# K and Q of an attention block as three products of float32r halves in place of one f32 product

## The chip, the cores and the metric

One Trainium2 chip, all 8 of its cores (two dies, cores 0 to 3 and 4 to 7). Each core runs the same program on two of the 16 batches; nothing is exchanged between the cores. The metric is the time of one execution in microseconds (us) of the slowest core. Lower is better.

## What is computed

The reference is a transformer block: a cross attention whose keys and values are a given context with the newly projected keys and values put at its end, and a feed-forward network with 4-bit weights and low-rank additions.

```python
def attention(x, mask, k_cache, v_cache, Wq, bq, Wk, bk, Wv, bv):   # x is layernormed, 16 x 112 x 512
    Q = einsum('bqe,fe->bqf', x, Wq) + bq
    K_new = einsum('bqe,fe->bqf', x, Wk) + bk
    V_new = einsum('bqe,fe->bqf', x, Wv) + bv
    K = dynamic_update_slice(k_cache, K_new, (0, 375 - 112, 0))     # 375 keys
    V = dynamic_update_slice(v_cache, V_new, (0, 375 - 112, 0))
    scores = einsum('bqe,bke->bqk', Q, K) / sqrt(512) + mask
    return einsum('bqk,bke->bqe', softmax(scores), V)

x = x + attention(layernorm(x), ...)
x = x + ffn(layernorm(x), ...)   # relu(x1 @ w_up + b_up + x1 @ a_up @ b_up') @ w_down + ..., hidden size 2048
```

All arrays are f32 (the quantised weights int32). The change touches Q and K_new alone.

## The kernel before

All is written out by hand: each engine has one list of instructions, and semaphores order them between engines. P = 128 partitions, a core has NB = 2 batches of S = 112 rows, T = 224 rows together; E = 512 features are KT = 4 chunks of 128.

**Queues.** SyncE (SP) issues every transfer in one fixed order (lines 258 to 290): x of both batches, Wk in four transfers of 256 KB (line 261), Wq in two of 512 KB (line 262, helper `load_halves`, line 229), the biases `cols`, the context keys, the mask, Wv, and so on to the eight pairs of quantised FFN weights (`load_q`, line 250). `load_q(4)` and `load_q(6)` wait for work that still reads the memory that they overwrite.

**Layernorm and transposes.** VectorE (DVE) takes the statistics of x (lines 583 to 586), GpSimd the inverse root (line 305), and DVE writes `x_norm` in two halves of 256 columns a batch (line 589, `ln_apply`, line 465). TensorE (PE) transposes each half as soon as it is there (`x_transpose`, line 678), two transposes a half, with the results of a batch in two PSUM banks. ScalarE (ACT) copies three of these halves to `xT` (`xt_copy`, lines 317 to 321), DVE the fourth (line 591). Between the transposes stand matmuls on zeros (`keep_clock`, line 672; the counts are in `WARM`, line 49), which only keep PE at work.

**K and Q.** K is the first product (lines 823 to 832): for each chunk k and each of 4 feature tiles f, one f32 matmul with 128x128 weights from `wk` and the 224 columns of `xT`. PE waits for three copies of `xT` ahead of k = 0, for the fourth ahead of k = 2, and for each chunk of `wk`. Each f32 matmul is two instructions in the profile, so K has 32 and so has Q. Q (lines 833 to 842) takes `wq` unscaled and `x_scaled`, a copy of xT times 1/sqrt(512) that ACT makes (line 397). ACT also makes the float32r high half of xT (`x_split[0]`, line 398) and DVE the low half (line 596); only V_new uses these.

**After K and Q.** ACT adds the bias and rounds the result to a float32r high half (`k_copy`, line 323, `q_copy`, line 328), DVE takes the rest as a low half (`k_low`, line 468, `q_low`, line 479). Scores (`score`, line 686), V_new (`v_product`, line 699) and the second half of the FFN (lines 773 and 799) are already three products of such halves: high x high, high x low, low x high. Then follow softmax, the product with V (line 728), the second layernorm, and the FFN with 16 hidden tiles: up (line 765 as f32 for the first tiles, line 773 as halves from tile 6), the low-rank additions (lines 782 and 791) and down (line 799).

**Memory.** `wk`, `wq` and `wv_raw` stand ahead of the eight FFN pairs; high halves of V's weights and of K lie in pairs whose transfers come late.

## Time and profile before

| | |
|---|---|
| median of 3 executions | 111.62 us (111.36 to 111.96) |
| the profiled execution's own time | 111.75 us |
| its span on the slowest core, core 2 | 110.0 us |
| spans of the other cores | 108.5 to 109.8 us |
| busy in that span: PE, PE weight loads, DVE, ACT, POOL | 94%, 78%, 64%, 41%, 3% |
| share of PE in the chain of work that ended last | 88% |
| DMA: moved, mean | 18.32 MB, 167 GB/s |

Times in rows are microseconds from the span's start unless marked ns. A row of a timeline or of a group names line, engine, operation, what it writes <- what it reads, its shape and its count. The duration of a matmul is modelled and overlaps the next one, so the rate of PE is read from the start of one stretch to that of the next (the chain of waits gives it), not from the mean of one instruction. "PEld" is a weight load, "SPq" SyncE's queue issuing a transfer. The clock is the one that was granted to TensorE, as a share of 2.4 GHz.

### The profile page before, as it was taken

What the parts mean: (1) busy time and instruction counts of PE and PEld (TensorE: products, weight loads), DVE (VectorE), ACT (ScalarE), POOL (GpSimd) and SP (SyncE); (2) the same over time, 40 slices, a digit from 0 to 9 for tenths busy, and PEclk for the clock granted to TensorE, in tenths of its full rate; (3) what the DMA queues carried; (4) which work ended last, traced back from release to release, by engine and by line L of the source; (5) the groups of instructions that cost most, each with busy time, mean ns of one, the idle gap of its engine ahead of it and who ended that gap; (6) DMA issues with size and microseconds to landing.
All of it is one profiled execution on the core that took longest, in us unless ns stands there. A gap on an engine that the chain in (4) does not pass through costs nothing.

```text
span 110.0 us, 1397 instructions; the slowest of 8 cores (108.5 to 110.0 us)
## 1 busy us (share of the span) xinstructions
PE 103.1 (94%) x520; PEld 86.0 (78%) x520; DVE 70.0 (64%) x120; ACT 45.6 (41%) x88; POOL 3.5 (3%) x14
## 2 busy tenths in 40 slices
PE   5967999999999998999999999999999999999960
PEld 2337999988886475969898899889998899888730
DVE  0570076249732179788999999898989947331250
ACT  4036063376241003267937391928346633222200
POOL 3230000000000010100000000000000000000000
PEclk9999988888888888888888888888888888888888
DMA  3999999989999999999996300000000000000014
GB/s 86 153 218 326 358 325 261 250 215 247 286 300 276 336 384 358 287 320 349 367 359 264 146 16 0 0 6 0 0 0 0 0 0 6 0 0 0 0 33 134
DMA packets 7446, 18.32 MB, mean 167 GB/s; under 512 B 752, under 2 KB 2256, under 8 KB 7312
## 3 DMA queue, kind: packets, MB, share of 16 engines
q1 hardware_dynamic: 7440, 18.24, 54.2%
q8 instruction: 4, 0.07, 0.2%
q14 instruction: 2, 0.02, 0.0%
HBM read 17.78 MB, written 0.46 MB: 166 GB/s over the span
## 4 chain that ended last, share of the span: by engine, by line
PE 88%; DMA 7%; SPq 1%; DVE 1%; issue 0%; ACT 0%
PE ps L799 23%; PE ps L773 14%; PE ps L765 7%; PE ps L839 7%; DMA wk<-in_w_qkv 7%; PE ps L829 6%; PE ps L708 6%; PE ps L728 6%; PE ps L694 4%; PE ps L746 4%; PE ps L791 3%; PE ps L675 2%; PE ps L754 2%; PE ps L782 2%; PE ps L737 1%; SPq L259 1%
## 5 line engine op out<-in xcount | busy, mean ns | idle before, releaser
L799 PE MATMUL ps<-w_hi,hidT 128*112 128x512 f32 x64 | 25.0, 434 | 0.0
L373 ACT ACTIVATE w_hi<-w_real 128x1024 fp32r<-128x1024 f32 (+1 forms) x16 | 14.3, 897 | 8.8 <-DVE w_real L551 8.6
L558 DVE TENSOR_TENSOR w_lo<-w_real,w_hi 128x1024 fp32r<-128x1024 f32 (+1 forms) x16 | 16.3, 1023 | 2.2 <-ACT w_hi L373 2.1
L773 PE MATMUL ps<-z_split,w_hi 128*128 128x224 f32 x80 | 16.3, 302 | 0.0
L773 PEld LDWEIGHTS ps<-z_split,w_hi 128*128 128x128 f32 x80 | 15.1, 223 | 1.0
L799 PEld LDWEIGHTS ps<-w_hi,hidT 128*112 128x112 f32 x64 | 13.0, 202 | 3.0
L799 PE MATMUL ps<-w_lo,hidT 128*112 128x512 f32 x32 | 13.9, 434 | 0.0
L382 ACT ACTIVATE hidT<-ps,cols_sb 128x224 fp32r<-128x224 f32 x16 | 7.1, 441 | 15.2 <-PE ps L782 15.2
L773 PE MATMUL ps<-z_split,w_lo 128*128 128x224 f32 x40 | 12.2, 305 | 0.0
L541 DVE SCALAR_TENSOR_TENSOR w_real<-q_raw,scale_up_sb 128x512 f32<-128x512 int32 x16 | 10.9, 687 | 0.0
L564 DVE TENSOR_TENSOR hidT<-hid_raw,hidT 128x224 fp32r<-128x224 f32 x16 | 6.2, 390 | 7.1 <-ACT hid_raw L383 7.0
L551 DVE SCALAR_TENSOR_TENSOR w_real<-q_raw,scale_down_sb 128x1024 f32<-128x1024 int32 x8 | 9.8, 1220 | 0.0
L773 PEld LDWEIGHTS ps<-z_split,w_lo 128*128 128x128 f32 x40 | 9.0, 224 | 0.0
L675 PE MATMUL ps<-zeros 128*128 128x512 bf16 x22 | 7.6, 490 | 1.1 <-POOL zeros L295 1.1
L765 PE MATMUL ps<-zT,w_real 128*128 128x224 f32 x32 | 8.1, 404 | 0.0
L839 PE MATMUL ps<-x_scaled,wq 128*128 128x224 f32 x32 | 7.5, 404 | 0.0
L829 PE MATMUL ps<-xT,wk 128*128 128x224 f32 x32 | 6.7, 370 | 0.8 <-DMA wk<-in_w_qkv 0.8
L765 PEld LDWEIGHTS ps<-zT,w_real 128*128 128x128 f32 x32 | 7.0, 222 | 0.5
L839 PEld LDWEIGHTS ps<-x_scaled,wq 128*128 128x128 f32 x32 | 7.1, 223 | 0.2
L799 PEld LDWEIGHTS ps<-w_lo,hidT 128*112 128x112 f32 x32 | 6.5, 202 | 1.0
L829 PEld LDWEIGHTS ps<-xT,wk 128*128 128x128 f32 x32 | 6.2, 198 | 1.2 <-ACT xT L319 1.2
L383 ACT ACTIVATE hid_raw<-ps,cols_sb 128x224 f32<-128x224 f32 x16 | 7.0, 440 | 0.0
(84 smaller groups left out, 131.8 us busy)
## 6 DMA issues: line engine op xcount, KB each, us to landing
q_raw<-in_q_up_down SPq DMA_DIRECT2D x7, 1024.0 KB, 22.0
k_raw<-in_ctx_k SPq DMA_DIRECT2D x2, 528.0 KB, 11.7
wk<-in_w_qkv SPq DMA_DIRECT2D x4, 256.0 KB, 7.5
wq<-in_w_qkv SPq DMA_DIRECT2D x2, 512.0 KB, 9.3
wv_raw<-in_w_qkv SPq DMA_DIRECT2D x2, 512.0 KB, 11.4
v<-in_ctx_v SPq DMA_DIRECT2D x2, 512.0 KB, 11.8
q_raw<-in_q_up_down SPq DMA_DIRECT2D x2, 512.0 KB, 14.1
lora_raw<-in_lora SPq DMA_DIRECT2D x1, 1024.0 KB, 19.5
```

What stands on the lines that cost most here:

```text
L373: act.activation(w_part(0, n, part), w_real(n)[:, part, :], ACT.Copy).then_inc(w_hi, 1)
L382: act.activation(hidT[0][:, slot, :], ps[:, HID[slot], 0:T], ACT.Relu, bias=bias)
L383: act.activation(hid_raw[:, slot, :], ps[:, HID[slot], 0:T], ACT.Relu, bias=bias).then_inc(hid_hi, 1)
L541: dve.scalar_tensor_tensor(w_real(n)[:, 0, :].rearrange("p (k h) -> p k h", k=KT), q_raw(n)[:, 0, :].rearrange("p (k h) -> p k h", k=KT), ...
L551: dve.scalar_tensor_tensor(real[:, :, 1, :], raw_tile[:, :, 1, :], -ZERO_POINT, scale_down_sb[:].unsqueeze(1).broadcast_to([P, 2, E]), ALU ...
L558: dve.tensor_tensor(w_part(1, n, part), w_real(n)[:, part, :], raw(w_part(0, n, part)), ALU.subtract).then_inc(w_lo, 1)
L675: pe.matmul(ps[:, bank, :], zeros[:, 0:P // 2].bitcast(BF16), zeros[:].bitcast(BF16), start=True, stop=True)
L765: pe.matmul(ps[:, HID[n % HID_SLOTS], 0:T], w_real(n)[:, 0, k * P:(k + 1) * P], zT[:, k, :], start=(k == 0), stop=False)
L773: pe.matmul(ps[:, HID[n % HID_SLOTS], 0:T], w_part(a, n, 0)[:, k * P:(k + 1) * P], z_split[b][:, k, :], start=(k == 0 and (a, b) == PASSES ...
L799: mm = pe.matmul(ps[0:S, ACC[b], :], hidT[a][:, n % HID_SLOTS, rows_of(b)], w_part(c, n, 1), start=(n == 0 and (a, c) == PASSES[0]), stop= ...
L829: mm = pe.matmul(ps[:, K_NEW[f], 0:T], wk[:, k, f * P:(f + 1) * P], xT[:, k, :], start=(k == 0), stop=(k == KT - 1))
L839: mm = pe.matmul(ps[:, Q[f], 0:T], wq[:, k, f * P:(f + 1) * P], x_scaled[:, k, :], start=(k == 0), stop=(k == KT - 1))
```

## The change

xT is made once, as two float32r halves `xT[0]` (ACT, `x_high`, one copy of 448 columns a batch out of PSUM) and `xT[1]` (DVE, `x_low`, PSUM less the high half). The weights of K and Q are split chunk by chunk as they arrive: ACT writes the high half of 512 columns (`w_high`; the factor 1/sqrt(512) goes into Wq here), DVE the low half over the raw one. The new helper `project` runs 3 matmuls for each k and f: 48 for K and 48 for Q. Layernorm is applied, and a batch transposed, in one piece. Wq comes in four transfers of 256 KB. High halves of Wk and Wq lie in FFN pairs 3 and 7, so their loads wait for `kproj` and `qproj`. `WARM` has two zero matmuls after each batch's transposes in place of one. V_new, the scores and all that follows are as before.

```diff
-WARM = (12, 1, 1, 6, 0, 2)
+WARM = (12, 2, 2, 6, 0, 2)
 NP = HT // 2
 HID_SLOTS = 4
 WHOLE = 6
...
-        xT = m.sb("xT", [P, KT, T], F32)
+        xT = [m.sb(f"xT{h}", [P, KT, T], F32R) for h in range(2)]
...
-        over_hid = Map(m.at)
         hid_raw = m.sb("hid_raw", [P, HID_SLOTS, T], F32)
         hidT = [m.sb(f"hidT{h}", [P, HID_SLOTS, T], F32R) for h in range(2)]
-        x_scaled = over_hid.sb("x_scaled", [P, KT, T], F32)
-        x_split = [over_hid.sb(f"x_split{h}", [P, KT, T], F32R) for h in range(2)]
...
-        wk, wq = (m.sb(name, [P, KT, E], F32) for name in ("wk", "wq"))
-        wv_raw, wv_low_tile = m.shared(("wv_raw", "wv_lo"), [P, KT, E], (F32, F32R))
         pair_bytes = 4 * 4 * E
-        late = m.at + 4 * pair_bytes
-        kT = [Map(late).sb("kT0", [P, NB, KT, KPAD], F32R), k_low_tile]
-        wv = [Map(late + 2 * pair_bytes).sb("wv_hi", [P, KT, E], F32R), wv_low_tile]
+        pairs_at = m.at + 3 * 4 * KT * E
+
+        def projection(name, pair):
+
+            raw_tile, low = m.shared((f"{name}_raw", f"{name}_lo"), [P, KT, E], (F32, F32R))
+            return raw_tile, [Map(pairs_at + pair * pair_bytes).sb(f"{name}_hi", [P, KT, E], F32R), low]
+
+        wk_raw, wk = projection("wk", 3)
+        wq_raw, wq = projection("wq", 7)
+        wv_raw, wv = projection("wv", 6)
+        kT = [Map(pairs_at + 4 * pair_bytes).sb("kT0", [P, NB, KT, KPAD], F32R), k_low_tile]
+        assert m.at == pairs_at
...
-        X_T, AV, Z_T = ((0, 6), (1, 7)), ((0, 2), (1, 3)), ((2, 0), (3, 1))
+        X_T, AV, Z_T = (0, 1), ((0, 2), (1, 3)), ((2, 0), (3, 1))
...
-        s_wq = [sem(f"s_wq{i}") for i in range(2)]
+        s_wq = [sem(f"s_wq{k}") for k in range(KT)]
...
             def load_q(i):
-                if i == 4:
+                if i == 3:
+                    sp.wait_ge(kproj, KT)
+                elif i == 4:
                     sp.wait_ge(scored, NB)
                 elif i == 6:
                     sp.wait_ge(vproj, NB)
+                elif i == 7:
+                    sp.wait_ge(qproj, KT)
                 sp.dma_start(pairs[i][0][:].rearrange("p n w e -> p n (w e)"),
                              q_up_down[2 * i:2 * i + 2].rearrange("n p w e -> p n (w e)")).then_inc(s_q[i], 16)
 
...
-                sp.dma_start(wk[:, k, :], w_qkv[0, :, k * E:(k + 1) * E]).then_inc(s_wk[k], 16)
-            load_halves(wq, 1, s_wq)
+                sp.dma_start(wk_raw[:, k, :], w_qkv[0, :, k * E:(k + 1) * E]).then_inc(s_wk[k], 16)
+            for k in range(KT):
+                sp.dma_start(wq_raw[:, k, :], w_qkv[1, :, k * E:(k + 1) * E]).then_inc(s_wq[k], 16)
...
-            def xt_copy(b, half):
-                act.wait_ge(xt_t, 2 * b + half + 1)
-                act.activation(xT[:, k_of(half), rows_of(b)],
-                               ps[:, X_T[b][half], 0:KT // 2 * S].rearrange("p (k s) -> p k s", k=KT // 2),
-                               ACT.Copy).then_inc(xt_copied, 1)
+            def x_high(b):
+                act.wait_ge(xt_t, b + 1)
+                act.activation(xT[0][:, :, rows_of(b)],
+                               ps[:, X_T[b], 0:KT * S].rearrange("p (k s) -> p k s", k=KT), ACT.Copy).then_inc(x_hi, 1)
+
+            def w_high(k, loaded, stage, split, scale, done):
+                act.wait_ge(loaded[k], 16)
+                act.activation(split[0][:, k, :], stage[:, k, :], ACT.Copy, scale=scale).then_inc(done, 1)
 
...
-            xt_copy(0, 0)
-            xt_copy(0, 1)
-            xt_copy(1, 0)
-            act.wait_ge(xt_copied, 3)
-            act.wait_ge(x1_copied, 1)
-            act.activation(flat(x_scaled[:]), flat(xT[:]), ACT.Copy, scale=SCALE).then_inc(x_scale_done, 1)
-            act.activation(flat(x_split[0][:]), flat(xT[:]), ACT.Copy).then_inc(x_hi, 1)
+            x_high(0)
+            x_high(1)
+            for k in range(KT):
+                w_high(k, s_wk, wk_raw, wk, 1.0, wk_hi)
+            for k in range(KT):
+                w_high(k, s_wq, wq_raw, wq, SCALE, wq_hi)
...
+            def x_low(b):
+                dve.wait_ge(x_hi, b + 1)
+                dve.tensor_tensor(xT[1][:, :, rows_of(b)],
+                                  ps[:, X_T[b], 0:KT * S].rearrange("p (k s) -> p k s", k=KT),
+                                  raw(xT[0][:, :, rows_of(b)]), ALU.subtract).then_inc(x_lo, 1)
+
...
             for b in range(NB):
-                for half in range(2):
-                    ln_apply(b, x_norm[0:S, b, cols_of(half)], x_in[0:S, b, cols_of(half)])
-            dve.wait_ge(xt_t, 2 * NB)
-            dve.tensor_copy(xT[:, k_of(1), rows_of(1)],
-                            ps[:, X_T[1][1], 0:KT // 2 * S].rearrange("p (k s) -> p k s", k=KT // 2)).then_inc(x1_copied, 1)
+                ln_apply(b, x_norm[0:S, b, :], x_in[0:S, b, :])
+            for b in range(NB):
+                x_low(b)
+            for k in range(KT):
+                dve.wait_ge(wk_hi, k + 1)
+                dve.tensor_tensor(wk[1][:, k, :], wk_raw[:, k, :], raw(wk[0][:, k, :]), ALU.subtract).then_inc(wk_lo, 1)
+            for k in range(KT):
+                dve.wait_ge(wq_hi, k + 1)
+                dve.scalar_tensor_tensor(wq[1][:, k, :], wq_raw[:, k, :], SCALE, raw(wq[0][:, k, :]),
+                                         ALU.mult, ALU.subtract).then_inc(wq_lo, 1)
             dve.wait_ge(s_cols, 16)
             dve.tensor_scalar(bq_scaled[:], cols_sb[:, COL_BQ:COL_BQ + KT], SCALE, None, ALU.mult).then_inc(bq_ready, 1)
-            dve.wait_ge(x_hi, 1)
-            dve.tensor_tensor(flat(x_split[1][:]), flat(xT[:]), raw(flat(x_split[0][:])), ALU.subtract).then_inc(x_lo, 1)
...
-            def x_transpose(b, half):
-                pe.wait_ge(norm, 2 * b + half + 1)
-                for k in range(KT // 2):
-                    at = half * E // 2 + k * P
-                    last = pe.transpose(ps[:, X_T[b][half], k * S:(k + 1) * S], x_norm[0:S, b, at:at + P],
+            def x_transpose(b):
+                pe.wait_ge(norm, b + 1)
+                for k in range(KT):
+                    last = pe.transpose(ps[:, X_T[b], k * S:(k + 1) * S], x_norm[0:S, b, k * P:(k + 1) * P],
                                         ident[0:S, 0:S])
                 last.then_inc(xt_t, 1)
+
+            def project(banks, w, high, low, done):
+
+
+                for k in range(KT):
+                    order = [(i, j, f) for i, j in PASSES for f in range(KT)]
+                    if k == KT - 1:
+                        order = [(i, j, f) for f in range(KT) for i, j in PASSES]
+                    pe.wait_ge(high, k + 1)
+                    for i, j, f in order:
+                        if (i, j, f) == (1, 0, 0):
+                            pe.wait_ge(low, k + 1)
+                        elif (i, j, f) == (0, 1, 0):
+                            pe.wait_ge(x_lo, NB)
+                        mm = pe.matmul(ps[:, banks[f], 0:T], w[i][:, k, f * P:(f + 1) * P], xT[j][:, k, :],
+                                       start=(k == 0 and (i, j) == PASSES[0]),
+                                       stop=(k == KT - 1 and (i, j) == PASSES[-1]))
+                        if k == KT - 1 and (i, j) == PASSES[-1]:
+                            mm.then_inc(done, 1)
 
...
             def v_product(b):
                 for half in range(2):
                     if b == 0:
-                        pe.wait_ge(x_lo, 1)
                         pe.wait_ge(wv_hi, half + 1)
                     for i, j in KEY_PASSES:
                         if b == 0 and j == 1:
                             pe.wait_ge(wv_lo, half + 1)
                         for k in (2 * half, 2 * half + 1):
-                            mm = pe.matmul(ps[0:S, V_NEW[b], :], x_split[i][:, k, rows_of(b)], wv[j][:, k, :],
+                            mm = pe.matmul(ps[0:S, V_NEW[b], :], xT[i][:, k, rows_of(b)], wv[j][:, k, :],
                                            start=(k == 0 and (i, j) == KEY_PASSES[0]),
                                            stop=(k == KT - 1 and (i, j) == KEY_PASSES[-1]))
...
-            for half in range(2):
-                x_transpose(0, half)
+            x_transpose(0)
             keep_clock(WARM[1])
-            for half in range(2):
-                x_transpose(1, half)
+            x_transpose(1)
             keep_clock(WARM[2])
-
-
-            pe.wait_ge(xt_copied, 3)
-            for k in range(KT):
-                if k == KT // 2:
-                    pe.wait_ge(x1_copied, 1)
-                pe.wait_ge(s_wk[k], 16)
-                for f in range(KT):
-                    mm = pe.matmul(ps[:, K_NEW[f], 0:T], wk[:, k, f * P:(f + 1) * P], xT[:, k, :],
-                                   start=(k == 0), stop=(k == KT - 1))
-                    if k == KT - 1:
-                        mm.then_inc(kproj, 1)
-            for half in range(2):
-                if half == 0:
-                    pe.wait_ge(x_scale_done, 1)
-                pe.wait_ge(s_wq[half], 16)
-                for f in range(KT):
-                    for k in (2 * half, 2 * half + 1):
-                        mm = pe.matmul(ps[:, Q[f], 0:T], wq[:, k, f * P:(f + 1) * P], x_scaled[:, k, :],
-                                       start=(k == 0), stop=(k == KT - 1))
-                    if half == 1:
-                        mm.then_inc(qproj, 1)
+            pe.wait_ge(x_hi, NB)
+            project(K_NEW, wk, wk_hi, wk_lo, kproj)
+            project(Q, wq, wq_hi, wq_lo, qproj)
             pe.wait_ge(k_lo, KT)
             score(0)
             v_product(0)
```

## Rows read from the trace of the kernel before

**Rows 1.** The cores: span, mean granted clock.

```profile
core 2: 110.0 us, clock 0.835
...
core 6: 109.3 us, clock 0.833
```

**Rows 2.** The chain of waits of core 2: start us, us, what.

```profile
1.65 7.28 DMA wk<-in_w_qkv
...
9.06 6.67 PE ps L829 x32
15.73 7.35 PE ps L839 x32
```

**Rows 3.** The chain of waits of core 6.

```profile
8.57 6.49 PE ps L829 x32
15.06 7.35 PE ps L839 x32
22.41 2.55 PE ps L694 x12
...
28.11 2.31 PE ps L694 x12
```

**Rows 4.** The chain of core 2 in the up and down projections.

```profile
68.56 0.23 PE ps L791 x2
...
70.37 1.59 PE ps L773 x12
```

**Rows 5.** The weight loads of K on core 2: duration min/median/max, ns.

```profile
L829 PEld LDWEIGHTS ps<-xT,wk x32: 187/191/224, 9.0 to 15.1; 128*128 128x128 f32 x32
```

**Rows 6.** Windows of core 6: us, each engine busy (x), PEclk, DMA share, GB/s.

```profile
9.00:13.00 4.00, 4.00 (x23) 4.00 (x22) 0.00 (x0) 1.67 (x2) 0.00 (x0) 1.00 0.92 219
13.00:14.00 1.00, 1.00 (x7) 0.98 (x6) 0.00 (x0) 0.00 (x0) 0.00 (x0) 0.89 1.00 348
14.00:22.00 8.00, 8.00 (x36) 7.75 (x35) 4.76 (x9) 3.89 (x8) 0.00 (x0) 0.81 1.00 283
```

**Rows 7.** Timeline of core 6 up to K: start us, us, what, [idle before].

```profile
1.10 5.12 PE L675 MATMUL ps<-zeros 128*128 128x512 bf16 x12 [1.10 <-POOL zeros L295]
...
6.29 1.58 DVE L465 TENSOR_SCALAR x_norm<-x_in,mean_var,rstd 112x256 f32<-112x256 f32 x4
...
6.85 0.64 PE L682 MATMUL ps<-ident,x_norm 112*128 112x112 f32 x4 [0.62 <-DVE x_norm L465]
...
7.27 0.62 ACT L319 ACTIVATE xT<-ps 128x224 f32<-128x224 f32 x2 [5.25 <-PE ps L682]
...
8.47 6.58 PE L829 MATMUL ps<-xT,wk 128*128 128x224 f32 x32
```

**Rows 8.** Groups by line, core 2: busy us, mean ns, idle before.

```profile
L355 ACT ACTIVATE lora_b_up<-lora_raw 128x512 fp32r<-128x512 f32 x4 | 2.5, 629 | 0.0
...
L501 DVE TENSOR_TENSOR v<-ps,rows_sb 112x512 f32<-112x512 f32 x2 | 1.4, 692 | 1.9 <-PE ps L708 1.8
```

**Rows 9.** The transfers of wk on core 6: issues, then us to landing.

```profile
L261 SPq DMA_DIRECT2D wk<-in_w_qkv x4: 422/432/432, 1.6 to 3.1; - x4
...
DMA to landing us min/median/max: 4.8/5.8/9.2
```

**Rows 10.** The transfers of wq on core 6, in the same way.

```profile
L229 SPq DMA_DIRECT2D wq<-in_w_qkv x2: 432/432/432, 3.5 to 4.0; - x2
...
DMA to landing us min/median/max: 10.8/11.3/11.8
```

**Rows 11.** Timeline of core 2: copies of K and Q, and the load of pair 3.

```profile
14.51 1.70 ACT L325 ACTIVATE kT<-ps,cols_sb 128x224 fp32r<-128x224 f32 x4 [4.18 <-DMA cols_sb<-in_cols]
...
23.12 0.45 ACT L330 ACTIVATE qT<-ps,bq_scaled 128x224 fp32r<-128x224 f32 x1 [0.47 <-PE ps L839]
...
29.59 1.84 SPq L255 DMA_DIRECT2D q_raw<-in_q_up_down  x1
```

**Rows 12.** Timeline of core 2: a gap of TensorE ahead of the transposes.

```profile
6.52 0.64 PE L682 MATMUL ps<-ident,x_norm 112*128 112x112 f32 x4 [1.00 <-DVE x_norm L465]
```

More of the change, by code:

```diff
@@ L184, in build @@
             sem("u_done"), sem("up_done"), sem("vl_done"), sem("down_done"), sem("acc_done"))
-        xt_copied, k_copied, q_copied, exp_done, p_copied, z_copied = (
-            sem("xt_copied"), sem("k_copied"), sem("q_copied"), sem("exp_done"), sem("p_copied"), sem("z_copied"))
+        k_copied, q_copied, exp_done, p_copied, z_copied = (
+            sem("k_copied"), sem("q_copied"), sem("exp_done"), sem("p_copied"), sem("z_copied"))
         a_up_ready, a_down_hi, b_up_hi, b_down_hi, u_hi, vl_hi = (
@@ L190, in build @@
         w_hi, hid_hi, z_hi, z_lo = sem("w_hi"), sem("hid_hi"), sem("z_hi"), sem("z_lo")
-        x_scale_done, x_hi, wv_hi, kctx_hi = sem("x_scale_done"), sem("x_hi"), sem("wv_hi"), sem("kctx_hi")
-        x_lo, wv_lo, kctx_lo, k_lo, q_lo = sem("x_lo"), sem("wv_lo"), sem("kctx_lo"), sem("k_lo"), sem("q_lo")
+        x_hi, wk_hi, wq_hi, wv_hi, kctx_hi = sem("x_hi"), sem("wk_hi"), sem("wq_hi"), sem("wv_hi"), sem("kctx_hi")
+        x_lo, wk_lo, wq_lo, wv_lo, kctx_lo, k_lo, q_lo = (
+            sem("x_lo"), sem("wk_lo"), sem("wq_lo"), sem("wv_lo"), sem("kctx_lo"), sem("k_lo"), sem("q_lo"))
         sums, mean, stats, norm = sem("sums"), sem("mean"), sem("stats"), sem("norm")
-        bq_ready, x1_copied = sem("bq_ready"), sem("x1_copied")
+        bq_ready = sem("bq_ready")
         maxed, soft, inv = sem("maxed"), sem("soft"), sem("inv")
@@ L733, in z_transpose @@
                 for half in range(2):
-                    pe.wait_ge(norm, 2 * (NB + b) + half + 1)
+                    pe.wait_ge(norm, NB + 2 * b + half + 1)
                     for k in range(KT // 2):
```

## The prediction, made before the kernel was run

> **What bounds the kernel now.** First the cores: the slowest is core 2 with 110.0 us, but all lie close together, and core 6 with 109.3 us matters below [rows 1]. Then the chain of waits. On core 2 it runs through the transfer of the first chunk of Wk, which lands at 8.92 us, and from there K takes 6.67 us and Q 7.35 us, back to back on PE [rows 2]. On core 6 K starts at 8.57 us without waiting for Wk: there x is the late one (its statistics and transposes), and K and Q take 6.49 + 7.35 = 13.84 us [rows 3]. After Q the chain stays on PE on both cores, with short stretches of DVE and ACT, and holds no input transfer any more. So PE sets the end: what K and Q lose or gain on PE, and what their start loses, is carried to the end as it is. From the end of Q to the end of the span are 86.9 us on either core (110.0 - 23.08, 109.3 - 22.41), which I take over unchanged.
>
> **Term 1, the products.** Removed are 2 x 16 f32 matmuls, 64 instructions; Q's 32 take 7.35 us, 230 ns each. Added are 2 x 48 float32r matmuls with the same weights of 128x128 and 224 columns. The same shape runs in the FFN: 12 of them in 1.59 us, 132.5 ns each, while 2 with weights of 32 columns take 0.23 us, 115 ns each [rows 4]. The 224 columns alone thus take 115 ns, and a full weight load makes 132.5 of it. At this clock one product of K costs 3 x 132.5 = 398 ns in place of 460, and both projections 12.7 us in place of 14.7: 2.0 us less, 14%. The Trainium skill ("FP8 and Floating Point Precision", TensorE Precision Notes) says that a true f32 product is four passes through the array. Three in place of four would be 25%, 3.7 us of those 14.7; the row speaks for 14%, as the load of the weights shows beside 224 columns, and the sum goes by the row.
>
> Part of this runs at a higher clock. The weight loads of K take 187 ns in its first part and 224 at its end [rows 5]; the granted clock is 1.00 (the upper level, 2.4 GHz) up to 13 us, 0.89 in the microsecond after, and 0.81 of that level from then on [rows 6], so it falls at 13.43 us on core 6, and I take 13.47 for core 2. A product of halves at clock 1.00 is in no row. If all of it scales with the clock, it takes 132.5 x 0.8125 = 107 ns. The bounds are 93 ns (half of the 187 that an f32 instruction's 2 x 224 columns keep) and 132.5 ns (nothing scales). I take 107, as 230 and 187 stand in just this ratio.
>
> **Term 2, the start.** It comes later. On core 6 DVE ends `x_norm` at 6.29 + 1.58 = 7.87 us [rows 7]; two operations of 512 columns in place of four of 256 end no later. The transposes of batch 1 can start at 8.0: those of batch 0 now start at 7.1, when the whole row is there, four take 0.5 us, and two zero matmuls 0.4. From the start of two transposes to ACT's first copy are 7.27 - 6.85 = 0.42 us; two more add 0.24, so `x_high(1)` starts at 8.65. Two copies of 224 columns took 0.62 us, one 0.36; one of 448 columns lies between, say 0.55. Its end is 9.2. Then comes what is new on the path, `w_high(0)`: 629 ns for 512 columns [rows 8], so 9.8, and PE starts at 9.9 in place of 8.57 (1.3 us later). On core 2 Wk is the later one: 8.92 + 0.05 + 0.63 + 0.08 = 9.7, in place of 9.06 (0.6 later). The bounds of this term: -0.2 us if the copy takes 0.36, +0.4 us if ACT and DVE, which now alternate, hand over slower than in these rows.
>
> **Term 3, does the split keep up?** A chunk costs PE 12 x 107 = 1.3 us at first and 1.6 later, ACT 0.63 and DVE 0.69 [rows 8]. The low half of chunk 0 is there 0.75 us after the high one, PE needs it after 8 matmuls, 0.86 us; this is the tightest place, and I cost it at nothing, at most 0.2. `x_low` is 0.69 or less, beside the first four matmuls. The last chunk of Wk lands on core 6 at 3.1 + 9.2 = 12.3 us [rows 9]; high half 12.9, low half 13.6; PE comes to it at 9.9 + 3.9 = 13.8. The last half of Wq lands at 4.0 + 11.8 = 15.8 [rows 10]; PE needs its last chunk at about 20. Four issues of 0.43 us in place of two move all later issues on SP by 0.9 us, but transfers land 5 to 12 us after their issue behind others, so the bytes set the landing. What ACT and DVE have before `k_copy` and `k_low` (8 high halves, 8 low halves, 5 us each) lies in time in which both mostly idled; if it ran late, the copies of K would have until the scores, 5 us. The waits on SP: pair 3 was issued at 29.59 us, long after K [rows 11], pair 7 later still; nothing is held up behind them. Gone are `x_scaled`, `x_split` and the copy by DVE, all off the path.
>
> **Term 4, the end of Q.** The last chunk now gives one finished feature tile every 0.40 us, before one every 0.9. Four copies of 224 columns in a row take 1.70 us, 0.42 each [rows 11], so the last copy of Q ends about 0.62 us after PE is done; before it ended 23.12 + 0.45 - 23.08 = 0.49 after. The scores of batch 0 already lose 2.55 - 2.31 = 0.24 us to this wait [rows 3]; now 0.13 more.
>
> **The sum.** Core 6: from 9.9 to 13.43 us PE does 3.53 / 0.107 = 33 matmuls, the other 63 take 8.35 us, which is 21.78. The same reckoning for the kernel before (8.57 to 13.43 us are 26 instructions of 187 ns, 38 more take 8.74) gives 22.17 against 22.41 in the trace; I keep this remainder of 0.24. With term 4: 22.15, and 22.15 + 86.9 = 109.0. Core 2: 9.7 to 13.47 are 35 matmuls, 61 take 8.08: 21.55 + 0.24 + 0.13 = 21.92, and the span 108.8. So core 2 gains 1.2 us, core 6 only 0.25, and core 6 becomes the slowest with 109.0 against 110.0. The profiled execution took 111.75 us for its span of 110.0; it would be 110.75. The median is 0.13 lower, so I forecast 110.6 us. What can be told from no change in this kernel is about 0.5%, 0.56 us.
>
> **Rivals.**
> *More gain.* At 93 ns the 33 matmuls save 0.46 us more, 110.1; if also the clock fell 2 us later, another 0.4, 109.8. For it: three halves do less work in the array than four passes. Against it: 132.5 against 115 in rows 4.
>
> *The clock falls sooner; no change.* If the fall comes with the first product of halves, core 6 loses 33 x 25.5 ns = 0.84 us, and the time is 111.45. For it: products of halves follow each other with few pauses, and the FFN, which is full of them, runs at 0.81 throughout. Against it: the scores and V_new show no further drop. The Trainium skill ("TensorE: Matmul & The Clock Gate", the peak-current limiter) describes such a drop of a whole die to 13/16 of the clock under the matmuls of several cores, and says that it depends on the data; by that rule the time of the fall may move either way. The start could reach the same end: 0.5 us more of delay on the slowest core with a tight low half gives 111.2.
>
> *The split starves PE's clock; slower.* Between the last zero matmul and the first product PE now idles about 1 us on core 6 and 1.3 on core 2, after a stretch of sparse transposes. At the start the twelve zero matmuls of core 6 take 5.12 us, 427 ns for 512 columns, the lower level of 1.2 GHz [rows 7]. If K began at that level and kept it for the 3.5 us that it has at the upper one in the sum, half of the 33 matmuls would be left over, 16.5 x 132.5 ns = 2.2 us, and the time is 112.8. It decides as soon as the granted clock shows less than 1.00 before 13 us. Against it: a gap of 1.00 us ahead of the first transposes on core 2 [rows 12] left the clock up.
>
> **How the numbers follow.** The forecast gets 0.52. More gain gets 0.13, no change 0.23, slower 0.10, and 0.02 is left for what I have not seen, such as a late chunk of Wq. Nearly all of the first two is faster by over 0.5%, part of the first falls just short: faster 0.62, same 0.26, slower 0.12. The range starts at 109.8, the end of the larger gain, and reaches to 111.9, past no change with a late start; it leaves out the lost clock.
>
> **What would show it.** Right: K's first product at 9.6 to 10.0 us on every core, released by ACT's `w_high`; 48 products of K and 48 of Q, 107 ns apart up to 13.4 us and 132 after, Q's end at 21.9 to 22.2; the wait of the scores for the last copy of Q grown by 0.1; the rest of the chain unchanged in its lengths; a core with late x as the slowest. Wrong: PE waiting for the low half of Wk or for a chunk of Wq; products of halves at other than 132 ns at clock 0.81; the fall of the clock at another time than 13.2 to 13.8; PE waiting for DVE or a transfer after Q.

## The result, and the profile after

The changed kernel takes 102.21 us in the median (101.89 to 102.30, and one execution of 110.02), the kernel before beside it 111.58 us: a ratio of 0.916, interval 0.912 to 0.919. The forecast was 110.6 us with a range of 109.8 to 111.9. The gain is 9.4 us, not 1.0. The profiled execution took 101.89 us for a span of 100.1 us. In the execution of 110.02 us, and in a further one of 110.05 us, one pair of neighbouring cores had a mean granted clock of 0.83 to 0.84 and spans of 108.0 to 108.2 us, while the other six cores ran at about 1.00.

The cores of the changed kernel, to be held against [rows 1]:

```profile
core 0: 99.8 us, clock 1.000
core 1: 97.7 us, clock 1.000
core 2: 100.1 us, clock 0.997
core 3: 97.6 us, clock 0.995
core 4: 100.1 us, clock 1.000
core 5: 97.6 us, clock 0.995
core 6: 99.5 us, clock 0.996
core 7: 97.8 us, clock 0.994
```

Every core had 0.83 to 0.84 before and has 0.99 to 1.00 now. The windows of core 2, after (us, each engine busy (x instructions), granted clock, DMA share, GB/s):

```profile
9.00:13.00 4.00, 3.77 (x34) 3.80 (x35) 2.72 (x5) 1.92 (x5) 0.00 (x0) 1.00 0.91 181
13.00:14.00 1.00, 1.00 (x12) 1.00 (x11) 0.51 (x1) 1.00 (x2) 0.00 (x0) 1.00 1.06 386
14.00:22.00 8.00, 8.00 (x66) 7.65 (x65) 6.63 (x15) 6.13 (x13) 0.00 (x0) 1.00 0.96 271
22.00:60.00 38.00, 35.26 (x191) 27.21 (x191) 29.15 (x55) 17.45 (x38) 1.10 (x2) 1.00 0.98 296
60.00:95.00 35.00, 34.95 (x231) 29.75 (x230) 29.62 (x42) 18.46 (x36) 0.00 (x0) 1.00 0.13 52
```

In [rows 6] the third number from the end is 0.89 in the microsecond after 13 and 0.81 from 14 on; here it stays at 1.00, the upper level of 2.4 GHz, to the end. TensorE (PE) is not less busy: it works through the whole of the second window, as in [rows 6], with 12 products of halves where 7 f32 instructions stood.

The chain of waits of core 3, after, shows what that is worth:

```profile
9.18 10.95 PE ps L719 x96
20.14 2.40 PE ps L733 x12
22.54 2.78 PE ps L746 x12
25.32 2.05 PE ps L733 x12
...
62.94 1.33 PE ps L811 x12
```

K and Q end at 20.14 us, and from there to the end of this core are 97.6 - 20.1 = 77.5 us, where 86.9 stood before. The scores without their wait take 2.05 us (2.31 before), the 12 matmuls of a hidden tile 1.33 (1.59 in [rows 4]). So of the 11.7 us between this core and core 6 of before (109.3 us), 9.4 come after Q, in code that the change does not touch, and 22.41 - 20.14 = 2.3 ahead of it, [rows 3].

In this execution the even cores end 2 us later than the odd ones. The waits of core 2, after (us in total, times, longest):

```profile
DVE logits L510 <- DMA logits<-in_mask: 1.9, 1, 1.9
...
DVE w_real L559 <- DMA q_raw<-in_q_up_down: 0.8, 2, 0.6
```

On the slowest core the chain no longer holds K and Q, as it did in [rows 2]. It goes through SyncE's issues and then the transfer of FFN pair 1, which lands at 44.33 us and for which DVE waits 0.20 us; on core 3, an odd one, it stays on PE for K and Q, as the rows above show:

```profile
28.07 16.26 DMA q_raw<-in_q_up_down
44.43 0.69 DVE w_real L559
```

### The profile page after: what moved, and what is told of

It reads as the page before. It is cut to its first block, busy times and chain, and to the rows that moved or that the text cites. A ratio compares the mean times of both kernels' runs of the same rounds, so it can differ in the third digit from the quotient of the medians.

```text
span 100.1 us, 1472 instructions; the slowest of 8 cores (97.6 to 100.1 us)
## 1 busy us (share of the span) xinstructions
PE 90.5 (90%) x553; PEld 72.7 (73%) x554; DVE 74.0 (74%) x126; ACT 47.8 (48%) x93; POOL 3.6 (4%) x14
## 4 chain that ended last, share of the span: by engine, by line
PE 46%; SPq 26%; DMA 16%; DVE 6%; issue 2%; DVEq 0%
PE ps L837 22%; DMA q_raw<-in_q_up_down 16%; PE ps L811 14%; PE ps L803 5%; SPq L272 4%; SPq L245 4%; PE ps L829 4%; SPq L249 3%; SPq L252 2%; SPq L243 2%; SPq L270 2%; SPq L234 1%; PE ps L820 1%; SPq L273 1%; DVE w_real L559 1%
## 5 line engine op out<-in xcount | busy, mean ns | idle before, releaser
L837 PE MATMUL ps<-w_hi,hidT 128*112 128x512 f32 x64 | 22.6, 394 | 0.0
L811 PE MATMUL ps<-z_split,w_hi 128*128 128x224 f32 x80 | 14.0, 276 | 0.0
L811 PEld LDWEIGHTS ps<-z_split,w_hi 128*128 128x128 f32 x80 | 12.6, 191 | 1.7 <-issue 1.0
L837 PEld LDWEIGHTS ps<-w_hi,hidT 128*112 128x112 f32 x64 | 11.2, 174 | 2.7
L837 PE MATMUL ps<-w_lo,hidT 128*112 128x512 f32 x32 | 12.6, 393 | 0.0
L803 PE MATMUL ps<-zT,w_real 128*128 128x224 f32 x32 | 6.7, 352 | 0.0
L829 PE MATMUL ps<-hidT,lora_a_down 128*32 128x224 f32 x32 | 5.9, 270 | 0.7 <-DVE hidT L582 0.7
L373 ACT ACTIVATE zT<-ps 128x224 f32<-128x224 f32 x4 | 1.3, 356 | 8.8 <-PE ps L775 8.8
L696 PEld LDWEIGHTS ps<-zeros 128*128 128x128 bf16 x24 | 2.6, 112 | 3.9 <-issue 1.8
L719 PE MATMUL ps<-xT,wk_hi 128*128 128x224 f32 x32 | 4.6, 276 | 0.8 <-ACT wk_hi L334 0.8
## 6 DMA issues: line engine op xcount, KB each, us to landing
v<-in_ctx_v SPq DMA_DIRECT2D x2, 512.0 KB, 13.4
q_raw<-in_q_up_down SPq DMA_DIRECT2D x2, 512.0 KB, 11.7
```

The source lines that it names most:

```text
L696: pe.matmul(ps[:, bank, :], zeros[:, 0:P // 2].bitcast(BF16), zeros[:].bitcast(BF16), start=True, stop=True)
L803: pe.matmul(ps[:, HID[n % HID_SLOTS], 0:T], w_real(n)[:, 0, k * P:(k + 1) * P], zT[:, k, :], start=(k == 0), stop=False)
L811: pe.matmul(ps[:, HID[n % HID_SLOTS], 0:T], w_part(a, n, 0)[:, k * P:(k + 1) * P], z_split[b][:, k, :], start=(k == 0 and (a, b) == PASSES ...
L829: mm = pe.matmul(ps[0:2 * R, LORA_V, 0:T], a_both, hidT[b][:, n % HID_SLOTS, :], start=(n == 0 and b == 0), stop=(n == HT - 1 and b == 1))
L837: mm = pe.matmul(ps[0:S, ACC[b], :], hidT[a][:, n % HID_SLOTS, rows_of(b)], w_part(c, n, 1), start=(n == 0 and (a, c) == PASSES[0]), stop= ...
```

## The experiments

The theory after the result was: the gain is the granted clock, and the clock stays up because K and Q no longer hold dense f32 products. Its rivals: the new start of PE (whole-row transposes, four zero matmuls in place of two), the four transfers of Wq, the values of the low halves, or chance. The clocks of all executions show the unit in which the clock falls: the cores 0 and 1, 2 and 3, 4 and 5, 6 and 7 fell always together, and one pair could fall without the others. So each kernel below is told by "pairs fallen / pairs seen" beside its time. One fallen pair is enough to set the time of all eight cores. The kernel before had 89 of 188 in all the runs beside these kernels, the changed one (with its repetition) 2 of 36. The cleanest measure of what a fall costs is the kernel before against itself: its cores have a median span of 109.3 us in fallen pairs and of 99.1 us at 0.99 or more, with the same program.

| kernel | before beside it: us, pairs fallen | median us | pairs fallen |
|---|---|---|---|
| e1 K and Q in f32 | 111.89, 12/28 | 112.56 | 13/16 |
| e2 Q in f32 | same | 103.50 | 0/16 |
| e3 K in f32 | same | 111.80 | 15/16 |
| e4 high halves only | same | 103.57 | 0/16 |
| r5 changed kernel again | 111.97, 13/28 | 103.66 | 0/16 |
| r6 before, with zero matmuls in K | same | 104.54 | 0/16 |
| r7 first chunk halves, rest f32 | same | 108.63 | 3/16 |
| r8 four products | same | 103.90 | 0/16 |
| r9 rest, then Q in f32 | 111.73, 22/28 | 106.34 | 0/16 |
| r10 one chunk of K in f32 | same | 102.54 | 1/16 |
| r11 Wq in two transfers | same | 102.24 | 0/16 |
| r12 mask earlier | same | 102.42 | 0/16 |
| r13 r7 with more zero matmuls | 111.58, 32/52 | 113.27 | 12/24 |
| r14 e1 with more zero matmuls | same | 112.40 | 11/24 |
| r15 zero matmuls, then Q in f32 | same | 103.17 | 0/16 |
| r16 two chunks of K in f32 | same | 111.25 | 39/40 |
| r17 K in f32, 5 us later | 103.09, 10/52 | 105.20 | 0/16 |
| r18 the last two chunks of K in f32 | same | 102.52 | 0/40 |

Rows that share "same" ran on one chip, one after the other. Most kernels have four executions, so each has 16 pairs, and pairs of one execution needn't be independent. The median of r7 lies between two groups: two of its four executions had a fallen pair.

### Which projection: e1, e2, e3

All three keep the changed kernel's start, splits and transfers, and put f32 products back where named. DVE makes an f32 copy `xF` of the transposes, and the low halves of the weights move to memory of their own.

```diff
+            def project_plain(banks, w, x, high, done):
+                for k in range(KT):
+                    pe.wait_ge(high, k + 1)
+                    for f in range(KT):
+                        mm = pe.matmul(ps[:, banks[f], 0:T], w[:, k, f * P:(f + 1) * P], x[:, k, :],
+                                       start=(k == 0), stop=(k == KT - 1))
...
-            project(K_NEW, wk, wk_hi, wk_lo, kproj)
-            project(Q, wq, wq_hi, wq_lo, qproj)
+            project_plain(K_NEW, wk_raw, xF, wk_hi, kproj)
+            project_plain(Q, wq_raw, xS, wq_hi, qproj)
```

(e1 has both lines, e2 the one of Q, e3 the one of K.)

> The changed kernel with K and Q multiplied in f32 again (2 x 16 f32 matmuls in place of 2 x 48 of float32r halves). All else stays as changed: whole rows in the layernorm, two zero matmuls, the splits by ACT and DVE, Wq in four transfers; PE still waits for each high half. Theory A (an unbroken stream of f32 products is what makes the granted clock fall): the clock falls to 0.81 about 4 us after K's start, near 13.5 us, on all cores, and the time is 111 to 113 us. Theory B (the later start, the gaps or the longer warm-up keep the clock up): the clock stays at 1.00, K and Q take about 12.0 us in place of 10.95, and the time is about 103.

> The changed kernel with Q alone in f32, K as halves. Theory A: the clock holds through K and falls some 4 us into Q, near 18 to 19 us, so only what follows runs at 0.81: 109 to 111 us. If a single projection of 6 us is too short to bring the fall, or theory B: clock 1.00 and 102.5 to 103.5 us.

> The changed kernel with K alone in f32, Q as halves. Theory A: the clock falls near 13.5 us as in the kernel before, 110 to 112 us. Theory B: clock 1.00 and 102.5 to 103.5 us.

e1 gave 112.56 us with 13 of 16 pairs fallen, so the start of the changed kernel is not what keeps the clock up. e2 kept the gain (103.50, 0 of 16), e3 lost it (111.80, 15 of 16): it is K, not Q. Windows and chain of core 0 of e3:

```profile
9.00:13.00 4.00, 3.71 (x20) 3.74 (x21) 3.66 (x7) 1.72 (x4) 0.00 (x0) 1.00 0.87 136
13.00:14.00 1.00, 1.00 (x7) 0.98 (x5) 0.00 (x0) 0.18 (x1) 0.00 (x0) 0.90 1.03 387
14.00:22.00 8.00, 8.00 (x56) 7.94 (x55) 5.49 (x11) 5.26 (x11) 0.00 (x0) 0.81 0.96 283
```

```profile
9.29 6.72 PE ps L744 x32
16.01 6.39 PE ps L734 x48
```

The clock falls near where it fell before (13.4 to 14.6 us on the eight cores, 13.2 to 13.9 before), and the 48 products of halves after it take 6.39 us, 133 ns each: at clock 0.81 they cost what the forecast said (132.5). The cores of e1 show the pairs:

```profile
core 0: 110.2 us, clock 0.834
core 1: 110.4 us, clock 0.835
core 2: 99.0 us, clock 1.000
core 3: 101.1 us, clock 0.997
core 4: 110.6 us, clock 0.836
core 5: 110.0 us, clock 0.837
```

Cores 0, 1 and 4, 5 fell, cores 2 and 3 ran the same program at the upper level in 99 to 101 us.

### Values and amount of the halves: e4, r8

```diff
-                        mm = pe.matmul(ps[:, banks[f], 0:T], w[i][:, k, f * P:(f + 1) * P], xT[j][:, k, :],
+                        mm = pe.matmul(ps[:, banks[f], 0:T], w[0][:, k, f * P:(f + 1) * P], xT[0][:, k, :],
```

> The changed kernel in which all three products of K and of Q are high x high, with the same instructions, waits and splits; the products with low halves are left out of the result. Theory A (the kind of product counts): nothing changes, clock 1.00, 102.2 us. Theory C (the numbers count: a product with a low half draws less, and that is what keeps the clock up): the clock falls to 0.81 within K or Q, 108 to 110 us.

e4 leaves the products with low halves out of the result and keeps the amount of work. It stayed up (103.57 us, 0 of 16), so it is not the small numbers of the low halves that spare the clock. r8 adds a fourth product, low x low, to each of K and Q:

```diff
+                PASSES = ((0, 0), (0, 1), (1, 0), (1, 1))
```

> The changed kernel with a fourth product, low x low, for each of K and Q: 128 products of halves in place of 96, some 14.6 us at 114 ns, longer than the 12 us of the f32 stream. If the length of dense matmul work brings the clock down, it falls, and the time is about 113. If the kind of product or the step does, the clock stays at 1.00, and the time is at most 102.2 + 3.7 = 105.9 us, less where slow cores waited for transfers anyway.

128 products of halves, one behind the other, did not bring the fall either: 103.90 us, 0 of 16. The chain of its core 3:

```profile
9.26 14.53 PE ps L720 x128
```

That is 113.5 ns each. The kernel was only 0.2 us slower than the changed one beside it (r5), though PE had 14.53 - 10.95 = 3.6 us more to do on this core. Its span grew by the same 3.6 us, to 101.2, but the other cores ended at 101 to 102 us as well. The even ones waited for transfers behind Q in the changed kernel, so part of what K and Q add there is probably taken from those waits.

### The changed kernel again, and the kernel before with zero matmuls: r5, r6

> The changed kernel once more, as the control on the same chip for the three beside it. Every theory expects the clock at 1.00 and about 102.2 us.

r5 repeats the changed kernel on another chip: 103.66 us, 0 of 16, so the result is no chance of one run. Its executions are 0.7 to 2.4 us longer than 102.2; single cores had a stretch at the lower level (granted clock 0.50, 1.2 GHz), in the profiled one, for example, core 4 from 50.6 to 54.0 us, after PE had idled for 1.9 us ahead of 49.7.

r6 is the kernel before with one line, two matmuls on zeros after each chunk of K, eight in all:

```diff
                     if k == KT - 1:
                         mm.then_inc(kproj, 1)
+                keep_clock(2, 0)
```

> The kernel before, with f32 products, and two matmuls on zeros after each chunk of K: 8 x 213 ns = 1.7 us of work added that serves nothing. Theory A (the unbroken f32 stream of K brings the clock down): broken into pieces of 1.5 us with 0.43 us of zeros, it no longer does, the clock stays at 1.00, and the time is 104.9 + 1.7 = 106.6 us, faster than the kernel before although it does more. If breaking the stream is not enough, the clock falls and the time is 111.9 + 1.7 = 113.5 us.

It does all that the kernel before does and more, and took 104.54 us beside 111.97, with 0 of 16 pairs fallen against 13 of 28. The timeline of PE and the windows of core 0 of r6:

```profile
10.01 1.68 PE L829 MATMUL ps<-xT,wk 128*128 128x224 f32 x8
11.53 0.59 PE L675 MATMUL ps<-zeros 128*128 128x512 bf16 x2
11.96 1.68 PE L829 MATMUL ps<-xT,wk 128*128 128x224 f32 x8
13.69 0.38 PE L675 MATMUL ps<-zeros 128*128 128x512 bf16 x1
```

(The second zero matmul behind the third chunk has no record in the trace.)

```profile
13.00:14.00 1.00, 0.95 (x6) 0.77 (x6) 0.00 (x0) 0.00 (x0) 0.00 (x0) 1.00 1.01 392
14.00:22.00 8.00, 8.00 (x44) 7.75 (x43) 4.94 (x10) 3.89 (x8) 0.00 (x0) 1.00 0.95 275
```

This shows that the clock carries the gain: K and Q are the same f32 products as before, and 7.4 us of gain are there, where the changed kernel beside it (r5) has 8.3. Whether a plain pause between the chunks would do as well as zeros was not tested. The Trainium skill ("TensorE: Matmul & The Clock Gate", Part 1, the peak-current limiter) says that operands of zeros do not trip the limit. r6 agrees, and shows in its numbers that zeros put between f32 products keep those from it too.

### How much f32, and where: r7, r13, r10, r16, r18

r7 makes the first chunk of K with halves and the rest of K and Q in f32; r13 is r7 with seven zero matmuls ahead of K in place of two.

> As e1_f32_kq (all K and Q in f32 within the changed kernel), but the first of K's four chunks as three products of halves. Theory D (it is the step from near rest straight into f32 products that brings the clock down, as Q in f32 behind K in halves did not): the clock stays at 1.00 on all cores, about 103.5 to 104.5 us. Theory A (the amount of f32 work): 28 of the 32 f32 products are left, the clock falls near 15 us, 111 to 113 us.

> r7_ramp (first chunk of K as halves, then K and Q in f32) with seven zero matmuls in place of two ahead of K, so that PE does not rest there and no core goes to the lower level of 1.2 GHz, which blurred r7_ramp. Theory D (the step into f32): few or no pairs of cores fall, 104 to 105 us. Theory A (an unbroken f32 stream of some us, wherever it begins): most pairs fall, as in r14 beside it, 112 to 114 us.

r7 stays unclear. In its profiled execution six cores went to the lower level in K (granted clock 0.50, from 10.5 to 12.2 us on), and the mean clocks point to the same for 17 of its 32 core runs, which hides what the question was. r13 cured that, and 12 of 24 pairs fell, at 15.0 to 15.4 us in the profiled execution, where its f32 products began at 11.7 to 12.2 us. So a first chunk of halves does not protect f32 products behind it.

r10 and r16 have chunk 0, or chunks 0 and 1, of K in f32 and all else in halves. The core of r16:

```diff
-            project(K_NEW, wk, wk_hi, wk_lo, kproj)
...
+            for k in range(2):
+                pe.wait_ge(wk_hi, k + 1)
+                for f in range(KT):
+                    pe.matmul(ps[:, K_NEW[f], 0:T], wk_raw[:, k, f * P:(f + 1) * P], xF[:, k, :],
+                              start=(k == 0), stop=False)
+            pe.wait_ge(x_lo, NB)
+            project(K_NEW, wk, wk_hi, wk_lo, kproj, 2)
```

> The changed kernel with only the first of K's four chunks in f32 (1.5 us), the rest of K and Q as halves. Theory D (the step): pairs fall as in e3_f32_k, and the time is 110 to 112 us. Theory A (an unbroken f32 stream of some us is needed): no pair falls, about 103 to 104 us.

> Two of K's four chunks in f32 (3 us), the rest of K and Q as halves, between r10_one_f32_chunk (1 of 16 pairs fell) and e3_f32_k (15 of 16). Theory A: the share of fallen pairs lies between, a few of 16, and the time is near 103 or 110 us from execution to execution. Theory D: none, as with one chunk.

One chunk brought 1 of 16 pairs down, two chunks 39 of 40, more than either theory had. The chain and windows of core 0 of r16:

```profile
10.13 3.27 PE ps L888 x16
13.39 9.43 PE ps L735 x72
```

```profile
13.00:14.00 1.00, 1.00 (x10) 1.00 (x9) 0.32 (x2) 0.63 (x1) 0.00 (x0) 1.00 1.09 309
14.00:22.00 8.00, 8.00 (x63) 8.00 (x62) 4.70 (x9) 3.90 (x8) 0.00 (x0) 0.82 1.04 293
...
60.00:95.00 35.00, 35.00 (x201) 31.44 (x201) 30.90 (x42) 18.53 (x32) 0.00 (x0) 0.81 0.04 15
```

16 f32 instructions in 3.27 us are enough. On this core they end at 13.4 us, and the clock falls only at 14.1, when products of halves run. Once down it stays down to the end (spans of 108.6 to 109.7 us on the eight cores), though what follows in K and Q is halves. r18 turns it round: chunks 0 and 1 halves, 2 and 3 in f32, from 12.7 to 13.1 us on.

> r16_two_f32_chunks (39 of 40 pairs fell) with the order turned round: the first two chunks of K as halves, the last two in f32, Q as halves. Theory O: few or no pairs fall, 102.5 to 103.5 us, as 2.7 us of halves stand ahead. Theory A (3 us of f32 suffice wherever they stand in K): nearly all pairs fall, some 3 us later than in r16_two_f32_chunks, near 16 us, 110 to 111 us.

0 of 40 fell, 102.52 us. But in this group of runs the kernel before fell in 10 of 52 only, and in 7 of its 13 executions no pair fell.

### A rest, zeros, or time ahead of f32: r9, r15, r14, r17

r9 lets PE wait for DVE's last low half of K before an f32 Q, r15 puts 11 zero matmuls in that place, r14 is e1 with seven zero matmuls ahead of K, r17 is e3 with 29:

```diff
-            project(Q, wq, wq_hi, wq_lo, qproj)
+            keep_clock(11, 6)
+            pe.wait_ge(xs_done, 1)
+            project_plain(Q, wq_raw, xS, wq_hi, qproj)
```

> As e2_f32_q (K as halves, Q in f32, no fall in 16 pairs of cores), but PE waits for the low half of K ahead of Q, some 2 us of rest. Theory D (the step from rest into f32 brings the clock down): pairs of cores fall to 0.81 within a few us of Q's start, and the time is about 109 to 111. Theory A' (f32 in Q is harmless wherever it starts, what counts lies in K's place: all cores ramping up at once): clock 1.00 and about 103.5 + 2 = 105.5 us.

> e2_f32_q (K as halves, Q in f32) with eleven zero matmuls (2.3 us) between K and Q, so that Q's f32 stream starts from products that draw little, without a rest that sends the clock to its lower level as in r9_rest_then_q. Theory D: pairs fall after Q's start, 109 to 111 us. Theory A with a stream as short as Q's 6 us not enough, or enough only in K's place: no pair falls, about 103.5 + 2.3 = 105.8 us.

> e1_f32_kq (K and Q in f32) with the same seven zero matmuls: the control for r13_ramp_warm. Theories A and D: most pairs fall (13 of 16 did in e1_f32_kq), 112 to 114 us. If it were the pause ahead of K that brings the fall, none falls, about 105 us.

> e3_f32_k (K in f32, Q as halves) with 29 zero matmuls ahead of K in place of two, so that K's f32 stream begins near 14.2 us in place of 9.3, as late as Q's in e2_f32_q. Theory P (the place in time counts: what runs beside K at 9 to 13 us): no pair falls, about 103.5 + 5 = 108.5 us. Theory O (the order counts: f32 as the first heavy stream brings the clock down, f32 behind products of halves does not): pairs fall near 18 us, 114 to 116 us.

If what stands right ahead of f32 products decided, a rest or zeros ahead of Q should bring the fall there as well. Neither did: the three kernels with Q alone in f32 (e2, r9, r15) had 0 of 48 pairs fallen, though r9 and r15 ran beside a kernel before with 22 of 28 and 32 of 52. r9 showed another price: after the rest its core 0 went to the lower level (0.50 from 20 to 23.4 us) and its Q took 7.7 us (19.10 to 26.78), where r15 has 6.05; 23 of its 32 core runs have mean clocks of 0.967 to 0.984, which such a stretch gives.

The chain of core 0 of r15:

```profile
9.19 5.59 PE ps L738 x48
14.78 2.39 PE ps L715 x11
17.17 6.05 PE ps L748 x32
```

r14 fell in 11 of 24 pairs, about as the kernel before does (32/52 beside it, 89/188 in all). r17 has K itself in f32, only later; the chain of its core 0:

```profile
8.34 6.26 PE ps L711 x29
14.60 6.05 PE ps L744 x32
20.65 5.35 PE ps L734 x48
```

0 of 16 fell. It cost 3% against the executions of the kernel before in which no pair fell either (ratio 1.030, interval 1.023 to 1.036): 29 zero matmuls take 6.26 us there, and K begins that much later.

### Transfers: r11, r12

r11 loads Wq in two transfers as before (ACT then waits for each half of Wq in place of each quarter, an edit not shown); r12 issues the mask of batch 1 ahead of three other loads, as the slowest core waits for it.

```diff
-            for k in range(KT):
-                sp.dma_start(wq_raw[:, k, :], w_qkv[1, :, k * E:(k + 1) * E]).then_inc(s_wq[k], 16)
+            load_halves(wq_raw, 1, s_wq)
```

```diff
             load_kctx(1)
+            load_mask(1)
             sp.dma_start(rows_sb[0:S, 0, :], rows[0].partition_broadcast(S)).then_inc(s_rows[0], 16)
             load_vctx(0)
-            load_mask(1)
```

> The changed kernel with Wq loaded in two transfers of 512 KB again. All theories: the clock is untouched at 1.00, and the time is the same as with four within 0.5%, as ACT has the first half of Wq before PE is done with K; at most 0.5 us slower where a core gets Wq late.

> The changed kernel with the mask of batch 1 loaded ahead of the bias row and the values of batch 0. In the changed kernel's trace it lands at 30.3 us and holds up the softmax of batch 1 on the cores that end last. If transfers are what the slow cores are bound by now, they end up to 1 us earlier, 101.2 to 102 us; if the next transfer (the quantised pair 1, waited for at 44 us) takes the place of this wait, the time stays.

102.24 and 102.42 us, against 102.21 of the changed kernel in its own group of runs: no cost or gain of the four transfers of Wq is to be seen. In r12 the slowest core, core 6, no longer waits for the mask, but its chain still holds the transfer of FFN pair 1, which lands at 45.16 us there. No version was found that is clearly faster than the changed kernel.

## Why the prediction was wrong, point by point

**The step that failed** is in term 1: "it falls at 13.43 us on core 6, and I take 13.47 for core 2", and with it the 86.9 us after Q, "which I take over unchanged". The fall of the clock was taken for a feature of the time, like a transfer's landing, while it answers to what PE does: f32 products at K's place bring it, in about half of the pairs with the kernel before and in 39 of 40 with two chunks, and products of halves nearly never (2 of 36, and none of 64 in e4, r8, r11 and r12). In the profiled execution of before all eight cores had fallen, which made it look certain; in the 47 executions beside the experiments that happened 5 times. The rival "the clock falls later" was thought of with 2 us and 0.4 us of gain; that it might not fall at all, which is worth (0.81 against 1.00) 86.9 - 77.5 = 9.4 us behind Q, was not. The forecast's own sentence that the FFN, full of products of halves, runs at 0.81 throughout was read as evidence against halves; r16 shows that a pair that has fallen stays down when halves follow, so the FFN said nothing on what makes it fall.

**Term 1, the price of a product.** At clock 0.81, 133 ns (e3) for 132.5. At 1.00, 10.95 / 96 = 114 ns for the 107 taken, inside the bounds of 93 and 132.5: halves do not scale fully with the clock. An f32 instruction takes 6.05 / 32 = 189 ns at 1.00 (r15, r17), so three halves save 2 x 189 - 3 x 114 = 36 ns of 378, 10%.

**Term 2, the start.** PE began K at 9.23 us on core 2 and 9.24 on core 6, for 9.7 and 9.9 forecast, which was 0.5 and 0.7 us too late. The timeline of core 2, after, against [rows 7]:

```profile
5.80 0.54 DVE L477 TENSOR_SCALAR x_norm<-x_in,mean_var,rstd 112x512 f32<-112x512 f32 x1
...
8.02 0.54 ACT L329 ACTIVATE xT<-ps 128x448 fp32r<-128x448 f32 x1 [0.39 <-PE ps L702]
...
9.23 1.13 PE L719 MATMUL ps<-xT,wk_hi 128*128 128x224 f32 x8 [0.81 <-ACT wk_hi L334]
```

The copy of 448 columns takes 0.54 us (0.55 said). On core 6, 0.5 of the 0.7 us are no matter of the change: x had landed for the first statistics at 3.79 us, 4.28 before, and `x_norm` was complete at 7.34, 7.87 before. On core 2 `x_norm` was complete at 7.33 us (7.55 before), and the first chunk of Wk, forecast to land at 8.92, had landed when the copy of xT ended at 8.56, as its high half follows at once. K is released by ACT's `wk_hi`, as forecast.

**Term 3** held: PE waited for no low half and no chunk of Wq that would show in the chain; the 96 matmuls of K and Q stand there as one piece. **Term 4** held: the scores of batch 0 lose 2.40 - 2.05 = 0.35 us to the last copy of Q, 0.24 before, 0.11 more for 0.13 forecast.

**The sum** was about right for the clock at which it was made. Four core runs of the changed kernel at 0.83 to 0.84 have spans of 108.0 to 108.2 us, for 108.8 and 109.0 forecast, while the kernel before has a median of 109.3 over 178 such core runs: 1.2 us. At mean clocks of 0.99 or more the medians are 98.45 (36 core runs) and 98.8 (27, r5) against 99.1 (184): 0.3 to 0.7 us. Ten executions of the kernel before had no fallen pair and took 101.84 to 104.88 us, the seven executions of the changed kernel without one 101.89 to 104.65. So the products and the start are worth about 1 us at the lower of these two clocks, and hardly anything at the upper one, where the slowest core waits for transfers; the other 8 to 9 us of the result are the clock. They are there only where the kernel before has a fallen pair: r18, in which no pair fell, was no faster than the executions of before without one (ratio 0.998, interval 0.992 to 1.004).

**The rivals.** "More gain" looked the right way, but by the wrong means: its 93 ns for a product of halves were 114, and its end of 109.8 us is 7.6 above the result. "The clock falls sooner" did not happen. "The split starves PE's clock" did not happen in the profiled execution, but its mechanism is real: core 7 of e1, windows from 11.6 us:

```profile
11.60:15.00 3.40, 3.40 (x11) 3.07 (x10) 3.40 (x6) 2.49 (x5) 0.00 (x0) 0.50 1.00 320
```

PE had rested on that core until 10.37 us. It had K and Q in 14.03 us where core 2 of the same run had 12.35, and a span 2.8 us longer. The Trainium skill ("TensorE: Matmul & The Clock Gate", Part 1, the peak-current limiter) was named in the prediction for a drop to 13/16 that depends on the data. The level agrees with this case (0.81 in the windows, and 13/16 is 0.8125). The whole die as its unit does not, as pairs fell without their neighbours; and where the section expects the drop once three cores of a die run dense matmuls, all eight cores ran dense products of halves at 1.00 to the end. The sentence that by this rule "the time of the fall may move either way" pointed at the right place and was given no price.

**What stays open.** Why f32 products at K's place bring the fall and at Q's do not. One description fits most runs: the fall comes with f32 products that begin before about 12.3 us, two chunks or more without zeros between them. Before, e1, e3, r13, r14 and r16 fell; those that begin at 12.7 us or later (e2, r9, r15, r17, r18) had 0 of 104 pairs fallen. It is a description and not a cause. It leaves out the single pairs that fell without such products, 1 of 16 in r10 and 2 of 36 in the changed kernel; the mean clocks of the latter, 0.834 to 0.838, are those of cores that fell at 13 to 15 us, so products of halves can see the fall as well, but neither execution has a trace. The step from r13 (11.7 to 12.2 us, 12 of 24) to r18 (12.7 to 13.1 us, 0 of 40) is also one from 56 to 16 f32 instructions, and one between two chips. And r17 and r18, which were to tell place in time from what stands ahead, ran beside a kernel before that fell in 10 of 52, a share that was 22 of 28 on another chip. They support the description and don't settle it. Also open is why two f32 chunks followed by halves (39/40, and 15/16 in e3) fall more often than all f32 (13/16, 11/24, 89/188), and what sets the share of one kernel from one group of runs to the next.

## What to carry to other kernels

Read the granted clock of every core before anything is summed: a step of it in the middle of a profile is a candidate for the largest term, and a change of the kind or density of PE's work near that step needs a case in which it never happens, with the whole rest of the kernel priced at the other level. One profiled execution can't say how sure such a step is; the clocks of all cores of all executions can. Where a fall is suspected, a few zero matmuls between the dense products (r6) are a test of one line.

## What the runs showed that was not expected

- The clock falls in pairs of neighbouring cores (0 and 1, 2 and 3, and so on), never one core alone. In the profiled execution of e1 two pairs are at 0.83 to 0.84 and two at 0.98 to 1.00; all four fell in 5 of 47 executions of the kernel before, but in 9 of 10 of r16.
- The share of fallen pairs of one and the same kernel runs from 10/52 to 22/28 between groups of runs; two groups on the same chip had 12/28 and 10/52.
- Eight zero matmuls that compute nothing made the kernel before 7.4 us faster.
- Products of halves with 224 columns take 114 ns at 1.00 and 133 at 0.81, a ratio of 0.86 where the clocks stand at 0.81. Those with 512 columns take 1.39 / 6 = 232 ns at 1.00 (chain of core 2, after) against 1.58 / 6 = 263 before, a ratio of 0.88.
- A rest of PE ahead of Q (r9: 3.6 us on core 0, 2.7 on core 3) was followed by about 3.4 us at the lower level of 1.2 GHz on both cores (0.50 from 20.0 and from 19.7 us).
